# Value product before projection piece in each unit of a fused attention

**Profile.** How to read it: one execution, slowest core, us unless ns; L and a number is a source line. 1 busy time by engine, 2 the same in 40 slices (tenths; PEclk the granted TensorE clock), 3 DMA queues, 4 the chain that set the end, 5 groups by cost and what they waited for, 6 DMA issues and landing times. The chain is left out here.

```text
span 3044.2 us, 52504 instructions
## 1 busy us (share of the span) xinstructions
PE 2825.1 (93%) x17305; PEld 2318.3 (76%) x17305; DVE 2072.7 (68%) x4604; ACT 1682.7 (55%) x3921; POOL 550.5 (18%) x456
## 2 busy tenths in 40 slices
PE   6999999969999999999999999999999999789998
PEld 5888888856777777777777777777777777589997
DVE  6555555457877777787877777777777787554442
ACT  3444444336666666666666666666666666554442
POOL 3211122020102021010110111202101021223332
PEclk9999999989999999999999999999999999999999
DMA  4212222044544445454454454545445444443431
GB/s 158 69 69 76 71 79 71 29 109 99 114 103 111 111 110 118 108 112 108 109 114 107 110 113 103 116 111 110 111 103 114 108 110 109 103 117 72 111 71 20
DMA packets 162830, 301.87 MB, mean 99 GB/s; under 512 B 31279, under 2 KB 86848, under 8 KB 162702
## 3 DMA queue, kind: packets, MB, share of 16 engines
q1 hardware_dynamic: 141422, 281.62, 36.3%
q0 software_dynamic: 21280, 18.89, 4.3%
HBM read 60.23 MB, written 39.06 MB: 33 GB/s over the span
## 5 line engine op out<-in xcount | busy, mean ns | idle before, releaser
L1074 DVE TENSOR_REDUCE a_nmax<-a_s_ps 128x2 f32<-128x1024 f32 x512 | 623.0, 1217 | 220.8 <-PE a_s_ps L982 201.6
L1182 ACT ACTIVATE a_probs<-a_s_ps,a_nmax 128x128 f32<-128x128 f32 (+3 forms) x1024 | 529.6, 525 | 163.0 <-DVE a_s_ps L1082 150.9
L981 PE MATMUL a_s_ps<-a_k_stack,a_q_stack 128*128 128x512 f32 x1024 | 430.4, 420 | 135.6 <-DMA a_k_stack<-a_k_halves 103.6
L1097 DVE TENSOR_SCALAR a_probs<-a_probs,a_rden 128x128 f32<-128x128 f32 (+3 forms) x1024 | 407.4, 440 | 9.2
L982 PE MATMUL a_s_ps<-a_k_stack,a_q_stack 128*128 128x512 f32 x1024 | 404.8, 395 | 0.0
L981 PEld LDWEIGHTS a_s_ps<-a_k_stack,a_q_stack 128*128 128x128 f32 x1024 | 193.7, 189 | 268.2 <-DMA a_k_stack<-a_k_halves 103.5
L1269 POOL TENSOR_TENSOR a_ao<-a_ao,a_part 128x512 f32<-128x512 f32 x96 | 127.5, 1328 | 1333.9 <-ACT a_part L1166 1333.9
L992 PE MATMUL a_pt_ps<-ident,a_probs 128*128 128x128 f32 x2560 | 364.5, 273 | 3.0 <-ACT a_pT L1192 2.9
L992 PEld LDWEIGHTS a_pt_ps<-ident,a_probs 128*128 128x128 f32 x2560 | 311.3, 141 | 73.5 <-issue 4.7
L1192 ACT COPY a_pT<-a_pt_ps 128x256 f32<-128x256 f32 (+3 forms) x256 | 177.4, 693 | 201.8 <-PE a_pt_ps L992 201.8
L960 PE MATMUL a_pj_ps<-a_x_hi,a_w_hi 128*128 128x512 f32 x512 | 226.9, 443 | 14.6 <-DVE a_x_lo L1056 10.2
(11 more groups left out here) (163 smaller groups left out, 6730.5 us busy)
## 6 DMA issues: line engine op xcount, KB each, us to landing
a_k_stack<-a_k_halves SPq DMA_DIRECT2D x512, 256.0 KB
a_q_stack<-a_q_halves SPq DMA_DIRECT2D x512, 128.0 KB
pT<-in_L_ffn_W SPq DMA_DIRECT2D x14, 1024.0 KB, 6.5
n_x<-in_L_attn_x SPq DMA_DIRECT2D x16, 512.0 KB, 6.4
n_base<-in_L_attn_x SPq DMA_DIRECT2D x16, 512.0 KB, 4.3
xnT_dram<-n_xnT SPq DMA_DIRECT2D x16, 512.0 KB, 5.5
h_dram<-n_h SPq DMA_DIRECT2D x16, 512.0 KB, 5.1
out<-n_base SPq DMA_DIRECT2D x16, 512.0 KB, 2.9
```

What stands on the lines that cost most here:

```text
L981: nc.tensor.matmul(s_ps[:, u % S_RING, h, :], lhsT, k_st[:, p % 2, h, 0, :], start=True, stop=False)
L1074: nc.vector.tensor_reduce(nmax[:, u % P_RING, :], s_ps[:, u % S_RING], AX_X, ALU.max, negate=True)\
L1097: last = nc.vector.tensor_scalar(pr, pr, rden[:, u % P_RING, h:h + 1], None, ALU.mult)
L1182: last = nc.scalar.activation(probs[:, u % P_RING, h, 0:n], s_ps[:, u % S_RING, h, 0:n], ACT.Exp, bias=nmax[:, u % P_RING, h:h + 1], accum ...
```

**Old kernel.**

| what | value |
|---|---|
| median of 3 runs | 3048.8 us (3047.45 to 3054.16) |
| span of the profiled execution | 3044.2 us |
| PE busy | 2825.1 us (93%) |
| DVE busy | 2072.7 us (68%) |
| ACT busy | 1682.7 us (55%) |
| POOL busy | 550.5 us (18%) |
| mean granted TensorE clock | 0.988 |

**Task.**

```python
q = (x @ Wq).reshape(B, N, H, Dh).transpose(0, 2, 1, 3)
kv = x @ Wkv                       # k and v likewise
s = jnp.einsum('bhid,bhjd->bhij', q * scale, k)
gm = jax.lax.stop_gradient(jnp.max(s, axis=-1, keepdims=True))
p = jnp.where(causal_mask, 0.0, jnp.exp(s - gm))
num = jnp.einsum('bhij,bhjd->bhid', p, v)
out = num / (jnp.sum(p, axis=-1, keepdims=True) + EPS)
out = out.transpose(0, 2, 1, 3).reshape(B, N, H * Dh)
return out @ Wo + bo
```

**Patch.** In TensorE's program for a unit the call of `values` moves ahead of the projection piece. The order in the other engines' programs stays.

```diff
                     if has_unit(b, u - 1):
                         turn(b, u - 1)
+                    if qb in (1, 2) and has_pair(b, p - 1):
+                        values(b, p - 1, (2 * qb - 2, 2 * qb - 1))
                     if has_piece(b, u):
                         piece = piece_at(u)
                         if piece[0] == "o":
                             out_project(b, piece[1], piece[2], uses_before(b, u))
                         else:
                             project(piece, uses_before(b, u), b + 1 + of_next(piece))
-                    if qb in (1, 2) and has_pair(b, p - 1):
-                        values(b, p - 1, (2 * qb - 2, 2 * qb - 1))
```

**Forecast.** Each head pair was taken as bound by a loop: k projection, its halves, stacking DMA, scores, TensorE's remaining work. 3048.8 - 26 (unit 2) - 3 (unit 1) + 6 (later q) gave about 3026 us, range 3005 to 3052.

**Outcome.** Run time went up by 1.1%.

The changed kernel took 3082.97 us (median of 4 runs, 3078.41 to 3085.7), beside 3048.25 us for the kernel before (4 runs): a ratio of 1.0107, with a 95% interval of 1.0093 to 1.0121. It is slower by 34.7 us.

What follows compares the result with a forecast made beforehand.

Steps and rivals of the forecast that it cites:

- q's delay: q leaves TensorE later by up to the value product, 0.87 us; cost taken as 0.05 us a pair, 6 us.
- The prediction's way to the other side: Stacks collide in DMA engines, or q's evacuation holds up the k projection: 0.4 us a pair, 3071 us; slower 0.15.
- changes of kind: Switches between fp32 and fp32r work on TensorE, units 1 and 2: three before, one after; 0.2 us saved in each unit.
- Two savings: In each of units 1 and 2: 0.10 us at the scores and, as an estimate, as much again before the values.
- the wait for the key stack behind unit 1: Scores behind unit 1 wait for the key stack, 0.78 us in one pair; the saving there turns into more waiting.
- The 3 us that were to be saved in 17 pairs: Unit 1's saving counts only in the 17 pairs whose scores did not wait for the key stack: 3 us.

**Why the prediction was wrong.**

Some words for what follows. Low(q) and low(k) are VectorE's instructions that work out the low parts of q and k, high(q) and high(k) ScalarE's copies of the high parts before them. A pair's time runs from the scores that wait for its key stack to those of the next pair. An ordinary pair touches no stretch at the lower clock and has no wait of 1.5 us or more; the turn pair is the one pair of a batch that has such a wait, at the turn to the next batch.

**The main cause: q comes 1.0 us later, and it had only 0.85 us to spare.** The pairs run round a loop that goes through the k projection and the key stack. The value product used to stand behind q in TensorE's queue, and q's evacuation (ScalarE's high part, VectorE's low part) hid behind it. In an ordinary pair of the kernel before, low(q) began 3.77 us after the pair's first scores (1617.68 to 1621.45) and ended 0.90 us before the k projection. With the value product in front, low(q) begins at 4.77 us (1638.64 to 1643.41), and the k projection starts 0.06 us after its end. The 1.00 us of delay less the 0.84 us by which the distance shrank leaves 0.16 us, by which the k projection, and with it the next pair's scores, comes later. The ordinary pair grew from 15.27 to 15.46 us (medians). With the new order in unit 2 alone, where q is, it is 15.46 us as well, and the kernel has the whole loss: 3084.49 us beside 3050.52 us. With the new order in unit 1 alone it stays at 15.27 us, and the kernel takes 3058.08 us beside the same 3050.52 us.

**The delay runs on two paths of the same length.** One is the k projection that waits for the bank, then ScalarE's high(k): 0.06 us, then 2.34 us from the k projection to low(k). The other is VectorE's own queue from the end of low(q) to low(k): 2.40 us (1644.10 to 1646.50) without idle time, where it had stood idle for 0.74 us of 3.19 us before. Freeing the bank by high(q) alone, so that k need not wait for low(q) (the low part of q is left out), left the ordinary pair at 15.43 us. Taking 0.55 us out of VectorE's queue between low(q) and low(k) (the normalisation of block 3 is left out) left it at 15.46 us. Both together brought it to 15.28 us. The same two steps in the kernel before left it at 15.27 us. So the cause of a pair's extra 0.19 us is shown from both sides. What is not shown is a recovery in the total time: with both steps the changed kernel still took 3084.01 us. Its turn pair was longer (17.72 us against 16.95), and so was its time at the lower clock (51.2 us against 34.1).

**The sum of the loss.** Taken pair by pair, an ordinary pair grew by 0.16 us on average (0.12 us in every second pair and 0.19 us in the others), which is 21 us for 128 pairs; the difference of the two medians, 0.19 us, would make it 24 us. The time at 1.2 GHz in the attention grew from 17.1 to 34.1 us, from 5 stretches of 3.4 us to 10; a pair with such a stretch took 16.7 to 17.0 us where an ordinary one took 15.3 to 15.5, so the five more cost 7 to 8 us. The turn pairs grew by 0.35 us, 0.19 us more than the ordinary ones' average, 3 us in 16 batches. That gives 31 to 32 us of the measured 34.7, and about 3 us are not placed. The clock's part and the turns' part are an account from the traces of one execution each; no run isolated them. What made the clock fall more often isn't settled: the kernels with the new order in unit 2 all had 34 us or more of it, those without 24 us or less.

**The term that failed first: q's delay was taken as 0.05 us a pair.** The prediction argued from one pair in which VectorE was late anyway, 0.42 us before the k projection. That pair stood just behind the turn of a batch. In an ordinary pair the distance is 0.90 us, and the shift of q has to be set against it. The term looked only at the q stack and how near it comes to the k stack. The stacks didn't collide: from the k stack's issue to the scores it was 6.90 us before and 6.91 us after (medians). The prediction's way to the other side, that q's evacuation holds up the k projection, was the right mechanism; it was named beside a collision of the stacks and priced at 0.4 us a pair, and it measured 0.16 to 0.19 us without a collision. So the mechanism had been seen; what failed was that the sum left it out.

**The term that failed second: a saving of 0.2 us in each of units 1 and 2 from fewer changes of kind.** This term was the whole forecast gain. The prediction said that a first matmul is longer when the work changes between plain fp32 (transposes, value product) and fp32r (projections, scores), and that the new order has fewer such changes. In unit 2 the saving measured 0.02 us. From unit 2's first transpose to unit 3's was 3.76 us before (1618.71 to 1622.47) and 3.74 us after (1639.67 to 1643.41). Two savings came as forecast: the scores behind a projection follow after 0.23 us and take 0.39 us, where values followed after 0.33 us and the scores then took 0.50 us. But the value product starts 0.53 us after the first of four transposes, where the projection started after 0.36 us, and the projection's first matmul after the values takes 0.50 us. The prediction counted the changes by the type of the numbers and took transposes to values as free. What the rows show is a cost wherever the tile goes from 128*128 to 128*64 or back, and of such changes the old order has two (into the values and out of them) and the new one too. The Trainium skill, in "TensorEngine Tiling (Array Packing)", section Key Properties, says that changing the tiling mode drains TensorE. By that rule the new order saves nothing; the trace agrees, with 3.76 against 3.74 us. That it is the width that costs is read from these rows; no run changed the width alone.

In unit 1 the new order costs time. By the distances of the starts (medians of 88 pairs) the value product begins 0.31 us after the first transpose where the projection began after 0.14, against 0.07 us saved behind the projection: 0.10 us more. The prediction had the wait for the key stack behind unit 1 grow by the saving; with the new order in unit 1 alone it shrank, from 98.0 to 85.4 us (700 to 2640 us). The 3 us that were to be saved in 17 pairs without that wait fell away too: the kernel before has a row for 16 waits of the same scores for ScalarE, at the turns of the batches (600 to 2600 us).

```profile
PE a_s_ps L981 <- ACT a_probs L1182: 31.7, 16, 2.7
```

**What held.** What unit 1 does is hidden in the wait for the key stack, as forecast, though it is a cost and not a saving: the ordinary pair is 15.27 us with the new order there alone. A loss of 0.28% (0.19% to 0.38%) stands beside it. In its one trace 3.9 us of the loss lie in the third pair of each batch; the cause of it stays open. That no instruction is added was right as well; PE's busy time grew by 55 us with the same count, so that figure isn't work.

**What to carry to other kernels.**

Work that stands behind a producer in an in-order queue hides the producer's evacuation. Before moving it in front, compare how far the producer slips with how long its result lies ready before the next user of the bank; take both from an ordinary stretch, and look at each consumer's queue too (here 1.00 us of slip against 0.85 us of room at the bank, and 0.74 us of idle time in VectorE's queue). A view of what a wait ends with can point at one engine when two tie: removing either alone shows next to nothing, and the test is to remove both. An ordinary stretch is not all of the kernel: here every version with the new order in unit 2 also lost time at the turns and at the lower clock, which no count of ordinary pairs shows.

**What the runs showed of the hardware.**

- Where TensorE's tile goes from 128*128 to 128*64 or back, 0.1 to 0.2 us more passed than between matmuls of one width: 0.33 us instead of 0.23 from the start of a projection's last matmul to the value product, 0.53 us instead of 0.36 from the first of four transposes to it, and 0.50 us instead of 0.40 for the first matmul behind it. It was so whether fp32 or fp32r work stood on the wide side. From fp32 transposes to an fp32r projection, both 128 wide, the first matmul took 0.48 us instead of 0.40.
- The granted clock fell to 1.2 GHz for stretches of 3.4 us within the attention. In the 122 pairs that were looked at, all five of the kernel before and all ten of the changed kernel began between 0.5 us before and 1.5 us after the end of TensorE's wait at a turn. These waits were as long in both, 2.15 and 2.13 us on average, so their length is not what made the stretches more frequent; what did is open. Here is one of the changed kernel: the middle row is the stretch, and the row above it holds the wait of 2.2 us, with TensorE busy for 1.75 of 3.60 us. TensorE was busy in the stretch and behind it. Columns: stretch, length, busy us of PE, PEld, DVE, ACT and POOL with instructions, granted clock, DMA share, GB/s.

```profile
1052.00:1055.60 3.60, 1.75 (x14) 1.48 (x12) 1.51 (x6) 1.01 (x3) 0.00 (x0) 1.00 0.82 231
1055.80:1059.10 3.30, 3.15 (x10) 2.33 (x12) 3.27 (x7) 2.41 (x8) 1.27 (x1) 0.50 0.00 0
1059.30:1063.00 3.70, 3.70 (x25) 2.82 (x21) 1.82 (x6) 1.66 (x7) 0.00 (x0) 1.00 0.00 0
```

- Once a batch VectorE stood idle for about 2.7 us before `add_eps`, with nothing that the profile shows; the waits of the changed kernel, 700 to 2640 us, have it 13 times. The scores' wait for ScalarE that follows was 28.2 us there, 30.1 us in the kernel before, and 42.5 us in the changed kernel with the bank freed early and the narrow normalise. Why it grew in that one isn't shown.

```profile
DVE a_den L1087 <- issue: 34.5, 13, 3.0
PE a_s_ps L981 <- ACT a_probs L1182: 28.2, 13, 2.5
```
